# Keys' and values' projections split into 128 + 64 features, with the 64 in row halves of TensorE, and the orders of three engines changed with them

**Profiler page.** How to read it: one execution, slowest core, us unless ns; L and a number is a source line. 1 busy time by engine, 2 the same in 40 slices (tenths; PEclk the granted TensorE clock), 3 DMA queues, 4 the chain that set the end, 5 groups by cost and what they waited for, 6 DMA issues and landing times.

```text
span 344.4 us, 8077 instructions
## 1 busy us (share of the span) xinstructions
PE 315.2 (92%) x2505; PEld 254.4 (74%) x2505; DVE 245.4 (71%) x728; ACT 169.5 (49%) x322; POOL 130.1 (38%) x151
## 2 busy tenths in 40 slices
PE   8968989899889889888899969999999999999986
PEld 8746777778768675556457547889888898888875
DVE  5556588698979797858559996666767667643795
ACT  2433766577657464425468405544444445433231
POOL 4731223132373637131764017753343343431000
PEclk9967999999999999989699999999999999999999
DMA  7896595865666455210132501333333233202951
GB/s 211 239 220 202 162 255 184 183 186 143 186 175 199 145 182 160 93 63 20 67 104 97 149 3 50 100 92 105 97 109 100 83 107 93 76 28 75 420 178 61
DMA packets 33061, 46.52 MB, mean 135 GB/s; under 512 B 5471, under 2 KB 27107, under 8 KB 32514
## 3 DMA queue, kind: packets, MB, share of 16 engines
q1 hardware_dynamic: 24994, 26.15, 27.3%
q0 software_dynamic: 4320, 10.92, 9.6%
q10 hardware_dynamic: 3712, 8.98, 8.1%
HBM read 21.55 MB, written 12.62 MB: 99 GB/s over the span
## 4 chain that ended last, share of the span: by engine, by line
PE 48%; DVE 20%; issue 10%; DMA 9%; SPq 5%; POOL 3%; ACT 3%; another core or an unknown queue 1%; POOLq 0%; DVEq 0%; ACTq 0%
PE ps L1693 26%; DMA stacks<-work 6%; PE ps L1399 3%; DVE mx L937 3%; DVE x_all L1306 3%; DVE fc_lo L1149 3%; PE ps L1742 2%; PE ps L1665 2%; POOL dispatched L515 2%; SPq L378 2%; PE ps L1359 2%; SPq L371 2%; PE ps L1432 2%; PE ps L1380 2%; PE ps L1524 2%
## 5 line engine op out<-in xcount | busy, mean ns | idle before, releaser
L571 POOL DMA_INDIRECT expert_rows<-v_s,slot_u x39 | 38.3, 983 | 59.0 <-ACT v_s L841 43.5
L937 DVE TENSOR_REDUCE mx<-ps 128x8 f32<-128x1024 f32 x32 | 39.1, 1222 | 15.6 <-PE ps L1399 14.9
L655 ACT ACTIVATE probs<-ps 128x1024 f32<-128x1024 f32 x32 | 32.6, 1019 | 16.1 <-PE ps L1432 16.1
L1256 DVE TENSOR_TENSOR act<-ps,sil 128x256 f32<-128x256 f32 x39 | 16.6, 425 | 29.1 <-ACT sil L834 24.0
L1693 PE MATMUL ps<-fc_hi,xs_hi 128*128 x78 | 34.2, 439 | 1.4 <-DVE xs_lo L1237 1.4
L834 ACT ACTIVATE sil<-ps 128x256 f32<-128x256 f32 x39 | 15.0, 384 | 40.9 <-PE ps L1693 39.7
L523 POOL TENSOR_TENSOR work<-work 128x512 bf16<-128x512 f32 x16 | 18.5, 1155 | 38.4 <-ACT work L624 38.3
L1693 PE MATMUL ps<-fc_hi,xs_lo 128*128 x78 | 30.8, 394 | 0.0
L1693 PE MATMUL ps<-fc_lo,xs_hi 128*128 x78 | 30.7, 393 | 0.0
L841 ACT ACTIVATE v_s<-ps,wt 128x256 f32<-128x256 f32 x39 | 18.5, 475 | 20.0 <-PE ps L1693 11.9
L1399 PE MATMUL ps<-stacks 96*128 96x128 bf16 x256 | 21.0, 228 | 5.7 <-DVE mx L937 4.6
(11 more groups left out here) (217 smaller groups left out, 841.4 us busy)
## 6 DMA issues: line engine op xcount, KB each, us to landing
stacks<-work SPq DMA_DIRECT2D x75, 128.0 KB, 4.1
xs_in<-dispatched SPq DMA_DIRECT2D x39, 129.0 KB
fc_s<-in_fc ACTq DMA_DIRECT2D x8, 512.0 KB, 3.5
stacks<-work POOLq DMA_DIRECT2D x18, 128.0 KB, 4.0
fc_s<-in_fc ACTq DMA_DIRECT2D x8, 256.0 KB, 4.1
stacks<-expert_rows SPq DMA_DIRECT2D x2, 1024.0 KB, 5.8
probs<-expert_rows SPq DMA_DIRECT2D x2, 1024.0 KB, 9.9
ctx_s<-in_ctx_t SPq DMA_DIRECT2D x8, 192.0 KB, 3.3
```

What stands on the lines that cost most here:

```text
L571: nc.gpsimd.indirect_dma_start(ys, bass.IndirectOffsetOnAxis(dst_u[:, r:r + 1], 0), y_out[:, r, :], None, bounds_check=2 * T - 1, oob_is_e ...
L655: nc.scalar.activation(probs[:, 2 * j + h], ps_t, ACT.Exp, scale=HD ** -0.5).then_inc(probs_ok[j][h], 1)
L937: nc.vector.reduce_max(mx[:, j, 8 * h:8 * h + 8], ps_s, AX_X).then_inc(max_ok[j][h], 1)
L1256: nc.vector.tensor_tensor(act[:, par], ps[:, 2 + par, FI:2 * FI], sil[:, par], ALU.mult).then_inc(act_ok, 1)
```

**Timings so far.**

- median of 3 runs: 343.14 us (342.77 to 346.29)
- the profiled execution's own time: 346.32 us
- its span: 344.4 us
- TensorE products / weight loads busy: 315.2 us (92%) / 254.4 us (74%)
- VectorE, ScalarE, GpSimd busy: 245.4, 169.5, 130.1 us

**Computes.**

```python
q  = (layernorm(x) @ Wq.T)                  # 256 -> 256, 16 heads of 16
kv = (ctx_768 @ Wkv.T)                      # 192 -> 512: keys and values
attn = softmax(where(mask, (q * 0.25) @ k.T, -1e9))
x = x + tanh(g_xattn) * (attn @ v)
n = layernorm(x)
top2 = top_k(n @ w_router, 2); scores = softmax(top2 logits)
moe = sum over the two experts of scores * (silu(proj) * gate) @ fc2[e]
x = x + tanh(g_ffn) * (moe + (silu(n @ gate_w) * (n @ up_w)) @ down_w)
```

**Change tried.** The host stores the last 64 features of the context and of both weights twice, on partitions 0 to 63 and 64 to 127. A step's keys and values are then four products over 128 rows (`keys_main`, `values_main`) and four over 64 rows: `keys_rest` reads the lower half of the partitions and `values_rest` the upper half, issued in turn. The order of the loop changes on TensorE, ScalarE and VectorE. The expert weights' loads go out earlier in ScalarE's order, in the middle of a step, and those of the shared expert at `s` of 5, 6, 7 instead of 2, 3, 4. The first dispatch gets a semaphore of its own (`scat_first`), so that group 4 waits for the dispatch of group 0 alone and group 5 for that of group 1.

```diff
-        wk_s = sb("wk_s", [KC, 2, 2, P])
-        wv_s = sb("wv_s", [KC, 2, D])
+        wk_s = sb("wk_s", [P, 2, 2, P])
+        wv_s = sb("wv_s", [P, 2, D])
-        ctx_s = sb("ctx_s", [KC, 2, 2, TG])
+        ctx_s = sb("ctx_s", [P, 2, 2, TG])
...
# ScalarE, loop over s
-                if live(s - 1) and s > 2:
-                    normed_t(s - 1)
                 if live(s - 4):
                     heads_out(s - 4, 1)
+                if live(s - 1) and s > 2:
+                    normed_t(s - 1)
+                if live(s) and s > 2:
+                    norm1(s)
+                if live(s - 3):
+                    exp(s - 3, 0, 0)
+                    max_t(s - 3, 1)
+                if live(s - 2):
+                    load_experts(s - 2)
+                if s in (5, 6, 7):
+                    to, of = ((gate_s, gate_w), (up_s, up_w), (down_s, down_w))[s - 5]
+                    sa.dma_start(to[:, :, :], of).then_inc(ffn_in, 16)
                 if live(s - 1):
                     first(s - 1, k_done, kst, k_pc, k_ok[0])
-                if live(s - 3):
-                    max_t(s - 3, 1)
-                    exp(s - 3, 0, 0)
-                if live(s):
+                if s == 2:
                     norm1(s)
                 if live(s - 3):
                     exp(s - 3, 0, 1)
...
-                if live(s - 1):
-                    second(s - 1, kr_ok, k_rest, k_pc, k_ok[1])
                 if live(s - 3):
                     heads_out(s - 3, 0)
                     exp(s - 3, 1, 0)
+                if live(s - 1):
+                    second(s - 1, kr_ok, k_rest, k_pc, k_ok[1])
                 if live(s - 5):
                     second_score(s - 5)
                     second_row(s - 5, 1)
-                if live(s - 2):
-                    load_experts(s - 2)
-                if s in (2, 3, 4):
-                    to, of = ((gate_s, gate_w), (up_s, up_w), (down_s, down_w))[s - 2]
-                    sa.dma_start(to[:, :, :], of).then_inc(ffn_in, 16)
...
# VectorE
-                elif 4 <= g < G - 2:
-                    ve.wait_ge(scat[0], 64 * 2)
+                elif g == 4:
+                    ve.wait_ge(scat_first, 64)
+                elif g == 5:
+                    ve.wait_ge(scat[0], 64)
...
                 if live(s - 2):
                     maxima(s - 2, 0, 0)
-                if live(s - 5):
-                    places(s - 5)
+                if live(s - 1) and s > 2:
+                    rest(s - 1, ps_kq, k_ok[0], k_pc, k_ok[2], k_rest, kr_ok)
                 if live(s - 4):
                     norm2(s - 4, 0)
                     norm2(s - 4, 1)
+                if live(s - 5):
+                    places(s - 5)
...
                     attended(s - 3, 1)
-                if live(s):
-                    rest(s, ps_kq, k_ok[0], k_pc, k_ok[2], k_rest, kr_ok)
                 if live(s - 3):
                     residual(s - 3, 1)
...
# TensorE
-            def keys(g):
+            def keys_main(g):
...
                 for c in range(2):
-                    for k in range(2):
-                        last = nc.tensor.matmul(ps_kq[:, TG * c:TG * c + TG], wk_s[:, k, c, :], ctx_s[:, g % 2, k, :],
-                                                start=k == 0, stop=k == 1)
-                last.then_inc(k_done, 1)
+                    nc.tensor.matmul(ps_kq[:, TG * c:TG * c + TG], wk_s[:, 0, c, :], ctx_s[:, g % 2, 0, :],
+                                     start=c == 0, stop=False)
+            def keys_rest(g, c):
+                last = nc.tensor.matmul(ps_kq[:, TG * c:TG * c + TG], wk_s[0:HK, 1, c, :], ctx_s[0:HK, g % 2, 1, :],
+                                        start=False, stop=c == 1)
+                if c:
+                    last.then_inc(k_done, 1)
+            def values_main(g):
...
+                for j in range(2):
+                    nc.tensor.matmul(ps_v[:, D * j:D * j + D], ctx_s[:, g % 2, 0, P * j:P * j + P], wv_s[:, 0, :],
+                                     start=j == 0, stop=False)
+            def values_rest(g, j):
+                last = nc.tensor.matmul(ps_v[:, D * j:D * j + D], ctx_s[HK:P, g % 2, 1, P * j:P * j + P],
+                                        wv_s[HK:P, 1, :], start=False, stop=j == 1)
+                if j:
+                    last.then_inc(v_done, 1)
...
+                if live(s - 4):
+                    router(s - 4)
                 if live(s - 2):
                     scores(s - 2, 1, 1)
-                if live(s - 4):
-                    router(s - 4)
                 if live(s):
                     normed_t(s)
-                    keys(s)
+                    keys_main(s)
                 if live(s - 3):
                     values_t(s - 3, 1)
                 if live(s - 2):
                     scores_t(s - 2, 0, 0)
...
+                if live(s):
+                    values_main(s)
+                if live(s - 2):
                     max_t(s - 2, 1)
                 if live(s):
-                    values_proj(s)
+                    for c in range(2):
+                        keys_rest(s, c)
+                        values_rest(s, c)
...
+    def with_rest_twice(a):
+        return np.stack([a[:128], np.concatenate([a[128:], a[128:]])], axis=1)
```

More of the change, by code:

```diff
@@ L58, in build_program @@
     TG = 2 * P
-    KC = ctx_t.shape[0]
+    HK = P // 2
     E = w_router.shape[2]
@@ L239, in build_program @@
                         ] + [row_6[:, :, :], row_7[:, :, :]]
-        ALL_0, ALL_1 = 64 * (G - 2), 64 * 2 + 16
+        ALL_0, ALL_1 = 64 * (G - 3), 64 * 2 + 16
         y_out = v_s[:, :, :, :].rearrange("p a b c -> p (a b c)")[:, 0:4 * D].rearrange("p (r c) -> p r c", r=4)
@@ L268, in build_program @@
             x2t_done xt_ok router_done lg_read dif_ok ex_ok oh_ok w_ok pos_done pos_read slots_ok cum_ok
-            scat0 scat1 table_ok words_ok pads_ok pad_out dve_link pool_link
+            scat0 scat1 scat_first table_ok words_ok pads_ok pad_out dve_link pool_link
             g0_done u0_done sig_read hid0_ok gu_done sil_ok hid_ok down_done base_ok
@@ L301, in build_program @@
         pos_done, pos_read, slots_ok, cum_ok = S["pos_done"], S["pos_read"], S["slots_ok"], S["cum_ok"]
+        scat_first = S["scat_first"]
         table_ok, words_ok, pad_out = S["table_ok"], S["words_ok"], S["pad_out"]
@@ L430, in _ @@
                     skip_runtime_bounds_check_because=CLAMPED)[1]
+            sp.wait_ge(scat_first, 64)
             sp.wait_ge(scat[0], ALL_0)
@@ L516, in dispatch @@
                         xs, bass.IndirectOffsetOnAxis(slot_u[:, g, m:m + 1], 0), rows_of[g][:, m, :], None,
-                        bounds_check=NULL_ROW + P - 1, oob_is_err=False).then_inc(scat[u == 1], 16)
+                        bounds_check=NULL_ROW + P - 1, oob_is_err=False).then_inc(scat[u == 1] if g else scat_first, 16)
             def third(g, taken, rest, second, out, ready):
@@ L726, in _ @@
                     second_row(s - 5, 0)
+                if live(s - 4):
+                    heads_out(s - 4, 1)
                 if live(s - 1) and s > 2:
                     normed_t(s - 1)
-                if live(s - 4):
-                    heads_out(s - 4, 1)
+                if live(s) and s > 2:
[8 more added lines that the diff above has]
+                    sa.dma_start(to[:, :, :], of).then_inc(ffn_in, 16)
                 if live(s - 1):
                     first(s - 1, k_done, kst, k_pc, k_ok[0])
-                if live(s - 3):
-                    max_t(s - 3, 1)
-                    exp(s - 3, 0, 0)
-                if live(s):
+                if s == 2:
                     norm1(s)
@@ L809, in _ @@
                 high_of_fc2(e)
+            sa.wait_ge(scat_first, 64)
             sa.wait_ge(scat[0], ALL_0)
@@ L1344, in keys @@
                 for c in range(2):
-                    for k in range(2):
-                        last = nc.tensor.matmul(ps_kq[:, TG * c:TG * c + TG], wk_s[:, k, c, :], ctx_s[:, g % 2, k, :],
-                                                start=k == 0, stop=k == 1)
-                last.then_inc(k_done, 1)
+                    nc.tensor.matmul(ps_kq[:, TG * c:TG * c + TG], wk_s[:, 0, c, :], ctx_s[:, g % 2, 0, :],
[6 more added lines that the diff above has]
+            def values_main(g):
+                if g == 0:
+                    pe.wait_ge(wv_in, 16)
+                pe.wait_ge(xnt_ok, g + 1)
+                for j in range(2):
[6 more added lines that the diff above has]
+                    last.then_inc(v_done, 1)
             def queries(g):
@@ L1372, in normed_t @@
                 last.then_inc(xnt_done, 1)
[L1374 to L1382, removed]
             def scores(g, j, h):
@@ L1565, in _ @@
             normed_t(0)
-            keys(0)
+            keys_main(0)
+            for c in range(2):
+                keys_rest(0, c)
             queries(0)
-            keys(1)
-            values_proj(0)
+            keys_main(1)
+            values_main(0)
```

(14 more changed lines are left out.)

**Effect.** New time over old: 1.0235, so slower.

| | before | after |
|---|---|---|
| median, side by side | 344.15 us (10 runs, 342.65 to 347.40) | 353.29 us (10 runs, 350.41 to 356.50) |
| ratio | | 1.0235, 95% interval 1.0185 to 1.0286: slower |
| span of the profiled execution | 344.4 us | 350.6 us (the execution itself 352.33 us) |
| products' busy time on TensorE | 315.2 us | 313.9 us |

A forecast was written before the change was run, and what follows sets the result against it. The prediction took the attention steps to be bound by TensorE, busy most of the time, together with a chain of waits through copies into the stacks. It summed 343.1 - 2 - 2 = 339.1 us, range 333.5 to 344.5.

The forecast's parts named there:

- Moving the loads should shorten a copy of 8.27 us towards 4.31: Attention steps, copies into the stacks: shared weights' loads three steps later, experts' loads mid-step; 2 of 4 us kept.
- The two row halves run side by side: TensorE's keys and values in attention steps: 64-row products overlap, about 0.95 us per pair, seven groups, at most 6.6 us.
- Most of that lies in the shadow of the copies: Next scores in attention steps: a faster TensorE waits longer for the queries' copies; a third kept, about 2 us.
- the opposite case: ScalarE's new order in attention steps: keys' copies to the stacks 0.85 us late in each of six steps, 348 us.
- The strongest way to the other side: ScalarE: second maxima behind an exponential of about 1 us, keys split later; 348 us; slower by over 1% had chance 0.18.

**Why the prediction was wrong.**

I forecast 339.1 us, faster; the kernel took 353.29 us beside 344.15, slower by 2.35% (1.85 to 2.86%).

**The main cause is the place of the weights' loads.** In the kernel after they go out in mid-step, while the small copies of the queries' pieces that TensorE needs next are in flight; these land late and TensorE stands. With the loads alone put back the ratio to the kernel before fell from 1.0235 to 1.0019 (0.9967 to 1.0072). The loads alone moved in the kernel before took 353.43 us (four runs, 348.12 to 357.01), about as much as the whole change, and the experts' loads alone 352.08 us, ratio 1.0171 (1.0062 to 1.0280). In the first step of the loop TensorE waited 3.00 us for the queries' copies, and the step took 18.82 us; before, these copies had landed before the loads went out, and it took 15.57 us. With the loads alone put back the wait was 0.66 us and the step 14.89 us.

Step by step:

- *Moving the loads should shorten a copy of 8.27 us towards 4.31; of these 4 us I keep 2 as gain.* This is the step that failed, and in the sign of the gain. The shortening itself came: with the loads alone moved in the kernel before, the longest copy of the keys' pieces on SyncE's queue took 5.6 us instead of 8.3, and ScalarE's waits of 2.04 and 2.98 us for these copies were gone. But at their new place the loads met the queries' copies, which TensorE needs within a few microseconds, and its waits for them grew from 0.6 to 4.3 us there and to 4.4 us in the kernel after. Instead of gaining 2 us the move lost about 2%. I read the long landing off the chain and did not ask which copies would meet the loads at their new place, although the timeline had the queries' six issues right there.
- *The two row halves run side by side and take 0.95 us off a step, 6.6 us at most.* Right as a mechanism. The rests of keys and values took 1.14 us in pairs and 1.99 us as 96-row products, a saving of 0.85 us. The Trainium skill, page "TensorE: Matmul & The Clock Gate", section "Why this matters for your kernels", says that products whose operands lie in different row groups, slices of 32 partitions each, run concurrently, with starts at most 4 ns apart. The trace agrees for halves of 64 rows, as far as its steps of 0.01 us can show: each pair starts 0.01 us apart or less.
- *Most of that lies in the shadow of the copies; I keep 2 us.* Not settled. With the loads put back, taking the halves out as well moved the ratio from 1.0019 to 1.0156. That is some 1.4% or 4.7 us, but the two intervals leave room for 2 us, and a lower granted clock may be part of it (0.956 to 0.971 in the runs without the halves, 0.951 to 0.990 in those with them).
- *The orders of three engines had no term in the sum but the opposite case.* They had a price: without the halves and with the old loads' place they cost 1.56% (0.83 to 2.29%), the first dispatch's own semaphore included. So halves and orders together come out level with the kernel before. With the new orders TensorE waited 2.7 to 7.2 us for the maxima's rows wherever the loads stood, with the old ones 1.0 to 1.4 us. Which of the reorderings costs it was not tried, except one.
- *The strongest way to the other side: second maxima behind an exponential, 348 us.* Right in direction, not in cause. With that pair alone turned back the kernel stayed at 354.27 us; with the loads put back as well it was 349.2 us, ratio 1.0086, no better than with the loads alone put back. The keys' later split, the other half of that sentence, was not run alone.

The larger context (256 instead of 192 KB a group) does not explain the loss: with the old loads' place it is there in full at 1.0019, and the kernel before with the loads moved is slow without it.

The low clock came behind some of the waits, but not behind all. From 40 to 50 us the granted clock was 0.83 of 2.4 GHz after the 3.00 us of standing, a mix of the two levels of 1.2 and 2.4 GHz, against 1.00 before; eight scores' products took 1.03 us at the lower level and some 0.62 at the higher. With the loads and the second maxima both put back, the clock stayed at 1.00 through a step (41.05 to 58.24) with a wait of 2.83 us; with the loads put back and the halves taken out, it was 0.83 over the same step (41.08 to 60.97) with a wait of 1.79 us. What decides it stays open.

**What to carry to other kernels.**

A bulk load of weights has no near deadline, but small copies in flight with it landed late here at either place, and the place decided which: the keys' pieces and a step's first copy of maxima's rows, or the queries' pieces and the second copy. Before moving one, list the copies that will be in flight at its new place and how soon each is needed; put it behind those with the nearest need, even if it then lengthens others. And price a bundle in parts: here a gain in products (some 1.4% by ratios whose intervals nearly touch) was cancelled by orders of 1.6%, and the loads' place cost 2% on top.

**What the runs showed of the hardware.**

A copy of 12 KB, issued on SyncE's queue amid 1.28 MB of loads from ScalarE's queue, took 5.17 us from issue to landing. The Trainium skill, page "DMA: Bandwidth & Descriptors", section "Issuing engines are not separate DMA queues", says that copies started by different engines run on the same 16 DMA engines and interleave. The trace agrees: the 3.00 us wait in the first step for SyncE's copies arose with ScalarE's loads and went with them (0.66 us with the loads alone at their old place). Where the granted clock fell behind such a wait, the products after it cost more as well: in the kernel after, eight transposed scores took 1.04 us at 75.12, behind a wait of 1.87 us, and 0.61 us at 78.37. So a late copy can be dearer than its wait, though the clock did not fall behind every wait.
